# Splitting the second feed-forward weight in pieces between the exponentials and masks of slot 2

## The edit

The cast of W2 into W2_h (one instruction of ScalarE) and the subtraction into W2_l (one of GpSimd) stood in front of the loop over the slots. They now stand in slot 2. ScalarE casts a quarter (128 x 512) behind the exponentials of steps 1, 3, 5 and 7, and GpSimd subtracts an eighth (128 x 256) behind the masks of steps 2 to 9, each waiting for its quarter. TensorE waits for all eight ahead of slot 3.

```diff
-            pool.wait_ge(in_W2, 16)
-            pool.wait_ge(W2_high, 1)
-            nc.gpsimd.tensor_tensor(W2_l[:].rearrange("p m n -> p (m n)"), raw_w,
-                                    W2_h[:].rearrange("p m n -> p (m n)").bitcast(F32), ALU.subtract).then_inc(W2_low, 1)
+            def W2_rest(m):
+                pool.wait_ge(in_W2, 16)
+                pool.wait_ge(W2_high, m // 2 + 1)
+                nc.gpsimd.tensor_tensor(W2_l[:, m, :], raw_w[:, D * m:D * (m + 1)], W2_h[:, m, :].bitcast(F32), ALU.subtract).then_inc(W2_low, 1)
...
                         where(diagonal, [[0, TB], [1, P]], 0, -1, ALU.is_ge, 0.0).then_inc(prob_done, 1)
+                    if s == 2 and 2 <= i < 2 + M1:
+                        W2_rest(i - 2)
...
-            act.wait_ge(in_W2, 16)
-            act.wait_ge(down_ps, B)
-            nc.scalar.copy(W2_h[:].rearrange("p m n -> p (m n)"), raw_w).then_inc(W2_high, 1)
+
+            def second_weights(n):
+
+                if n == 0:
+                    act.wait_ge(in_W2, 16)
+                    act.wait_ge(down_ps, B)
+                nc.scalar.copy(W2_h[:, 2 * n:2 * n + 2, :].rearrange("p m n -> p (m n)"), raw_w[:, 2 * D * n:2 * D * (n + 1)]).then_inc(W2_high, 1)
...
                         ln_apply(x3, 3, s - 2).then_inc(w_done, 1)
+                    if s == 2 and i in (1, 3, 5, 7):
+                        second_weights(i // 2)
...
                 if s == 3:
-                    pe.wait_ge(W2_low, 1)
+                    pe.wait_ge(W2_low, M1)
```

## What the kernel has to compute

```python
def _L1_ffn_ref(x, Wr, br, W1, W2):
    prob = softmax(xf @ Wr.T + br, axis=-1)
    _, idx = top_k(prob, TOP_K)
    mask[arange(n)[:, None], idx] = 1.0
    h = einsum('nf,ibf->nib', xf, W1.reshape(N_BLOCKS, BLOCK_SIZE, in_f))
    h = gelu(h, approximate=False) * mask[:, :, None]
    ...
# out = (h as n x 1024) @ W2.T, gated and added to x
```

## The kernel as it stood

| | |
|---|---|
| time, median of 3 (lowest to highest) | 217.46 us (217.01 to 217.65) |
| the profiled execution: time / span | 215.09 us / 213.3 us |
| mean granted clock of TensorE | 0.965 |
| PE busy | 169.9 us (80%) |
| DVE busy | 144.6 us (68%) |
| ACT busy | 120.9 us (57%) |
| POOL busy | 98.4 us (46%) |
| chain that ended last | PE 42%, DVE 23%, ACT 12%, POOL 10%, issue 7%, DMA 4% |

### One profiled run, no edit

One profiled execution on the slowest core, in us unless ns is written; L12 is line 12 of the kernel. 1 busy time (PEld: TensorE's weight loads), 2 busy tenths in 40 slices (PEclk: granted clock), 3 DMA queues, 4 the chain that ended last, 5 costly groups with the idle time before them and its releaser, 6 DMA issues.

```text
span 213.3 us, 4735 instructions
## 1 busy us (share of the span) xinstructions
PE 169.9 (80%) x1765; PEld 129.7 (61%) x1765; DVE 144.6 (68%) x405; ACT 120.9 (57%) x207; POOL 98.4 (46%) x169
## 2 busy tenths in 40 slices
PE   0049558877999777998668989699996999978994
PEld 0037334545676345654545549588795787968993
DVE  4978999776598997884486686668465343855312
ACT  2599953765965929987685603663636645320220
POOL 7861013102649364695835304753357533650451
PEclk9999997999999957999999799999999999999998
DMA  5687999322000005000000000000000000000001
GB/s 191 204 302 213 121 108 111 37 84 120 3 0 2 5 0 197 5 3 5 3 0 3 5 0 3 2 2 3 29 28 0 3 25 25 3 0 28 26 0 49
DMA packets 6206, 10.38 MB, mean 49 GB/s; under 512 B 1670, under 2 KB 5158, under 8 KB 5801
## 3 DMA queue, kind: packets, MB, share of 16 engines
q1 hardware_dynamic: 5033, 9.04, 18.4%
q10 hardware_dynamic: 1088, 1.05, 1.5%
q0 software_dynamic: 64, 0.00, 0.1%
HBM read 6.75 MB, written 1.05 MB: 37 GB/s over the span
## 4 chain that ended last, share of the span: by engine, by line
PE 42%; DVE 23%; ACT 12%; POOL 10%; issue 7%; DMA 4%; POOLq 0%; DVEq 0%; SPq 0%; ACTq 0%
PE PS L1397 7%; PE PS L1390 5%; PE PS L1329 5%; PE PS L1228 4%; PE PS L1315 3%; ACT xn L529 3%; PE PS L1363 3%; DVE bn L729 2%; DMA x<-in_W2T 2%; POOL W_l L488 2%; DVE g_h L1020 2%; DMA x<-in_x 2%; DVE xb L958 2%; ACT swT_s L638 2%; POOL g_l L512 2%
## 5 line engine op out<-in xcount | busy, mean ns | idle before, releaser
L512 POOL TENSOR_TENSOR g_l<-cx,g_h 128x256 fp32r<-128x256 f32 x32 | 23.6, 745 | 33.7 <-DVE g_h L1020 33.7
L687 ACT ACTIVATE prob<-PS 128x384 f32<-128x384 f32 x64 | 28.1, 490 | 18.8 <-PE PS L1316 18.0
L928 DVE TENSOR_REDUCE negm<-PS 128x2 f32<-128x512 f32 (+1 forms) x48 | 31.8, 686 | 9.7 <-PE PS L1294 8.9
L397 POOL TENSOR_SCALAR_AFFINE_SELECT prob<-prob 128x256 f32<-128x256 f32 x64 | 25.0, 408 | 21.1 <-ACT prob L687 20.9
L702 ACT ACTIVATE cx<-PS 128x256 f32<-128x256 f32 x32 | 12.3, 385 | 38.2 <-PE PS L1390 27.2
L1397 PE MATMUL PS<-W_h,g_h 128*128 128x256 f32 x64 | 19.9, 311 | 2.6 <-ACT cx L702 2.4
L425 POOL TENSOR_TENSOR rstd<-vare,half_neg 128x2 f32<-128x2 f32 x16 | 11.2, 697 | 23.4 <-DVE vare L725 23.3
L1020 DVE CAST g_h<-cx 128x256 fp32r<-128x256 f32 x32 | 11.0, 350 | 14.7 <-ACT cx L702 14.4
L1291 PE MATMUL PS<-caus_b,ident_b 128*128 128x256 bf16 (+1 forms) x48 | 15.7, 327 | 4.6 <-DVE negm L928 3.5
L1390 PE MATMUL PS<-wT_h,W_h 128*128 128x256 f32 x64 | 17.9, 280 | 0.0
L1390 PE MATMUL PS<-wT_h,W_l 128*128 128x256 f32 x64 | 17.9, 280 | 0.0
(11 more groups left out here) (204 smaller groups left out, 476.3 us busy)
## 6 DMA issues: line engine op xcount, KB each, us to landing
swT_s<-in_swT SPq DMA_DIRECT2D x1, 2048.0 KB, 7.8
kst<-prob SPq DMA_DIRECT2D x4, 512.0 KB, 14.0
x<-in_W1T SPq DMA_DIRECT2D x1, 1024.0 KB, 4.8
x<-in_W2T SPq DMA_DIRECT2D x1, 1024.0 KB, 4.7
out<-x SPq DMA_DIRECT2D x8, 128.0 KB, 1.7
x<-in_x ACTq DMA_DIRECT2D x2, 256.0 KB, 4.4
x<-in_x SPq DMA_DIRECT2D x2, 256.0 KB, 4.0
cx<-in_ctx SPq DMA_DIRECT2D x2, 256.0 KB, 6.2
```

The costliest lines, as they stand in the source:

```text
L397: return nc.gpsimd.affine_select(out=ap, in_=ap, pattern=pattern, base=base, channel_multiplier=mul, compare_op=op, fill=fill)
L512: nc.gpsimd.tensor_tensor(g_l[:, m, :], gT[:, n % 2, :], g_h[:, m, :].bitcast(F32), ALU.subtract).then_inc(g_low, 1)
L687: nc.scalar.activation(prob[:, u % NPROB, :], PS[:, 3 + u % 2, 0:S + P], ACT.Exp, scale=ATT_SCALE).then_inc(exp_done, 1)
L928: nc.vector.tensor_reduce(to, PS[:, n % 2, :].rearrange("p (h k) -> p h k", k=keys), AX.X, ALU.max, negate=True).then_inc(max_done, 1)
```

## Expected

TensorE's order was taken to bound slot 1 (gain about 0.2 us) and GpSimd's late eighth mask slot 2 (0.3 to 0.7 us later, gain counted): about +0.5 us, plus any clock loss. Predicted 218.1 us, range 216.8 to 219.4.

## Measured

The edit cost 0.93% of the run time.

| | before | the change |
|---|---|---|
| time, median of 20 | 216.57 us (214.22 to 217.65) | 218.05 us (216.81 to 220.51) |
| ratio, 95% interval | | 1.0093 (1.0061 to 1.0125) |
| the profiled execution: time / span | 215.09 / 213.3 us | 220.34 / 218.6 us |
| mean granted clock | 0.965 | 0.943 |

The ratio compares the fast executions of both kernels alone, so it is not the ratio of the two medians, which take in all 20. By the ratio the change costs 2.0 us (0.93% of 216.57), with an interval of 1.3 to 2.7 us; the medians differ by 1.5 us. The number forecast, 218.1 us, was reckoned from a start of 217.46 us, the median of three runs; over 20 runs the start was 216.57 us. What counts is the difference: 0.6 us was forecast, and 1.5 to 2.0 us came.

A forecast was written before the change was run, and what follows sets the result against it.

The forecast's parts named there:

- The gain of slot 1: Slot 1: with masks ready in time, the score pair and first product with the values start about 0.2 us earlier.
- The cost of the masks behind the rests: Slot 2: five rests precede the eighth mask, which ends at 116.8 to 117.2 us; slot 2 ends 0.3 to 0.7 later.
- ScalarE's four casts: Slot 2: four casts of W2 of about 0.55 us each fit into ScalarE's idle stretches.
- GpSimd's run was counted against the masks alone: Slot 2: GpSimd's rests delay the eighth mask; the second product, router's product, last scores and row-maximum units stand behind it.
- the forecast's sum of about +0.5 us: Whole kernel: slot 2 ending 0.3 to 0.7 us later, slot 1's gain already counted, gives about +0.5 us.
- a lower clock behind the longer wait: TensorE: some more time on top of +0.5 us if its longer wait makes its clock fall for longer; no size given.

## Afterwards

### Why the prediction had the direction right, and where its size fell short

**The gain of slot 1 was right.** W2's cast and the subtraction that makes its rest were moved out of the way of slot 1 and, in pieces, into slot 2. The forecast said that although the rest of W2 (4.52 us on GpSimd) stood on the chain of waits in front of slot 1's masks, its removal gives only 0.2 us, because TensorE's own order (score pairs that wait for exponentials) lies close behind. Measured from slot 1's first exponential to the layer norm's power (`rstd`) on GpSimd early in slot 2: 20.70 us before, 20.56 with the change, a gain of about 0.15 us. Over 6 us of GpSimd's and ScalarE's work left the chain there and nearly nothing came back.

**The cost of the masks behind the rests was right.** The forecast put five rests (of the eight subtractions of W2_l) of 0.65 to 0.745 us in front of the eighth causal mask and let slot 2 end 0.3 to 0.7 us later, with slot 1's gain of 0.2 us counted in. A rest took 0.73 us, and the second product with the values, which needs that mask, started 0.65 us later against the `rstd` power. Slot 2 is measured from that power to TensorE's first product of the hidden layer, 17.89 us before. In a kernel that kept just these five rests and ScalarE's four casts, and moved the other three rests behind VectorE's drop mask for the router, slot 2 was 0.52 us longer; less the 0.15 us of slot 1 that is about 0.4 us. That kernel measured 1.0016 (0.9981 to 1.0050) of before. ScalarE's four casts of 0.60 to 0.64 us are in it too, so they cost at most a part of that.

**The step that failed: GpSimd's run was counted against the masks alone.** The sum had no term for VectorE. Main cause of the measured loss: with rests between the masks GpSimd works from 111.38 to 122.02 us without a gap, and VectorE's cast of the row maxima into negp, an instruction of 0.18 us between operands in SBUF, is held in it for 2.93 us. TensorE's transposes of negp wait 2.28 us for it, and the last two pairs of scores, their exponentials and the six row-maximum units of the next batch stand behind those. Slot 2 is 3.13 us longer than before; it was 2.61 us less than that in the kernel with three rests moved, where the cast took 0.18 us. Moving them took away both the rests and the hold. One pause of GpSimd at that place, with all rests where the change puts them, separates the two: the cast took 0.82 us, slot 2 was 1.84 us shorter than with the change, and the time was 1.0025 (0.9993 to 1.0058) of before. The change without the pause was 1.0093 (1.0061 to 1.0125) and, in a second measurement, 1.0138 (1.0089 to 1.0187); the pause was timed on another chip, each beside the kernel before.

So by the traces the forecast's sum of about +0.5 us should have been about +0.4 + 2.6 = +3.0 us, 1.4% of 216 us. The second measurement is that much; the first is 2.0 us (1.3 to 2.7). The two traces of the change are of executions of 220.34 us (median 218.05) and 219.78 us (median 219.76), and whether the cast is held as long in the shorter executions is not shown; the fastest execution of the change, 216.81 us, is 2.6 us above the fastest before, 214.22 us. That the forecast of 218.1 us met the measured 218.05 us was luck: the time before, 217.46 us in three runs, was 216.57 us in twenty. As a difference it was 0.6 us against 1.5 us by the medians and 2.0 us by the ratio.

**The kind of wait could have been read beforehand, not its size.** The trace of the kernel before shows the same cast at two lengths. In slot 0 it meets the subtraction that makes W1's rest, VectorE's timeline first and GpSimd's below:

```profile
77.99 2.34 DVE L934 CAST negp<-negm 128x32 bf16<-128x32 f32 x1
80.36 1.09 DVE L935 TENSOR_TENSOR negr<-negm,negp 128x32 f32<-128x32 f32 x1
```
```profile
77.95 2.35 POOL L456 TENSOR_TENSOR W_l<-x,W_h 128x1024 fp32r<-128x1024 f32 x1
80.25 1.16 POOL L462 TENSOR_TENSOR xn<-xn,qparts 128x512 f32<-128x512 f32 x1
```

The cast takes 2.34 us beside an instruction of 2.35 us and ends 0.03 us behind it; the subtraction after it takes 1.09 us in place of 0.19 and ends 0.04 us behind the next one. In slot 2 the cast took 0.18 us, since GpSimd had a gap then. In slot 1 it came into a run of masks that a subtraction followed without a gap, and was held for a part of one mask only:

```profile
92.47 0.34 DVE L934 CAST negp<-negm 128x32 bf16<-128x32 f32 x1
```

From these traces a hold of about one rest, 0.7 us, was to be expected in the change; nothing in them showed one of 2.93 us. The Trainium skill, in "SBUF — State Buffer", section "Who interferes with whom", says that VectorE and GpSimd share one pair of SBUF ports, which one instruction holds from start to end, that casts and copies from SBUF to SBUF can take both ports, and that a reduction never contends. The traces agree with it: every instruction seen held has its operands in SBUF alone. With all eight rests behind the last mask, the row maxima from PSUM kept their 0.68 us beside them, and a reduction from SBUF to SBUF took 0.27 us (0.28 before).

**The clock has a part as well.** The forecast left room for a lower clock behind the longer wait. The busy time by stretches (us, then busy us and instructions of TensorE, its weight loads, VectorE, ScalarE and GpSimd, then the granted clock, DMA share, GB/s), for the kernel before and then for the second run of the change, shows it:

```profile
118.00:128.00 10.00, 8.76 (x80) 5.04 (x80) 7.40 (x27) 3.34 (x6) 1.60 (x4) 0.83 0.01 2
128.00:150.00 22.00, 20.25 (x193) 17.90 (x192) 15.43 (x47) 10.55 (x24) 11.43 (x22) 1.00 0.01 2
```
```profile
118.00:128.00 10.00, 7.70 (x63) 4.58 (x56) 7.98 (x23) 3.23 (x6) 4.25 (x10) 0.67 0.01 2
128.00:150.00 22.00, 19.69 (x172) 16.68 (x171) 14.31 (x34) 8.79 (x20) 9.80 (x18) 0.92 0.01 1
```

Behind the wait for negp the mean clock of the 10 us is 0.67 and not 0.83, so more of them at half speed (1.2 GHz), and the stretch after it lost 8% where it had lost nothing. The profiled executions therefore differ by more than slot 2 alone (spans of 218.1 and 213.3 us): from the first product of the hidden layer to the end it is 85.6 us before and 87.1 us here, 1.5 us beside the 3.1 us of slot 2. Since the clock also differs between executions of one kernel, the clock's share was not measured by itself.

**What stays open.** Why the cast was held through seven instructions of GpSimd and not through one. And ScalarE's casts were not tried alone; the bound on them is the 0.52 us above.

### What to carry to other kernels

Work that moves into an engine's idle time also closes the gaps that another engine needs. Before filling GpSimd's pauses, list VectorE's instructions between SBUF operands that fall into them and stand on the chain, however small; a trace shows such a meeting as one instruction with two durations, the long one ending where GpSimd's ends. Leave a pause at such a place (one wait was worth 0.7 to 1.1% here, by the two measurements of the change), or put the work where VectorE only reads PSUM.

### What the runs showed of the hardware that was not expected

Usually VectorE was held for just the GpSimd instruction that ran, even in an unbroken stream of GpSimd: with eight rests back to back, three held instructions took 0.62 to 0.76 us each, about one rest. But in three kernels the cast of the row maxima missed the end of the running instruction and then got its turn only when GpSimd paused: 2.93 us over seven instructions, 0.82 us where a pause was forced one mask later, 0.67 us where the run ended. In these it had come 0.31 to 0.33 us into a rest of 0.73 us, or 0.15 us into a mask of about 0.4 us; where it came 0.19 us into a rest it took 0.57 us, one rest alone. That looks as if a late comer loses its place, but coming late is not the whole of it. In slot 1 of the changed kernel the same cast came 0.42 us into a subtraction of 1.16 us and had its turn at the end of that one, though three masks followed without a gap (VectorE, then GpSimd):

```profile
93.39 0.78 DVE L942 CAST negp<-negm 128x32 bf16<-128x32 f32 x1
```
```profile
92.97 1.16 POOL L462 TENSOR_TENSOR xn<-xn,qparts 128x512 f32<-128x512 f32 x1
94.08 1.12 POOL L397 TENSOR_SCALAR_AFFINE_SELECT prob<-prob 128x256 f32<-128x256 f32 x3
```

What decides who comes next was not shown. The Trainium skill, in "SBUF — State Buffer", section "Summary: rules for kernel authors", says that the one that comes second is blocked until the first finishes; here the first finished and the second was still blocked, six times in a row, and the measurement decides. The price of such a meeting can therefore jump with a small shift: the cast took 0.57 us where it came 0.19 us into a rest, and 2.93 us where it came 0.32 us into one.
